# Leaving out covered semaphore waits and placing the bounds' product earlier in a fused attention stage

## The diff under test

In each round, waits of PE and DVE that an earlier wait of the same engine already implies are not made; waits that only the first fill of a kind needs are made at that fill and ahead of the wait on `v_fill`. ACT's two waits ahead of an exponential change places. The fill `b` goes from round 31 to round 29 of the unit before, and ACT's `bias` from step 56 to step 52 (from round 28 to round 26).

```diff
@@ -964,7 +964,7 @@
             for at, f in zip(KQ_AT, [("k", u + 1, c) for c in range(8)] + [("q", u + 1, c) for c in range(8)]):
                 R[first + at].insert(0, f)
                 R[first + at + 1].append(("s" + f[0], f[1], f[2]))
-            R[first + 31].append(("b", u + 1))
+            R[first + 29].append(("b", u + 1))
         if u // 2 + 1 < NU // 2:
             for at, j in zip(V_AT, range(8 * (u % 2), 8 * (u % 2) + 8)):
                 R[first + at].insert(0, ("v", u // 2 + 1, j))
@@ -1178,12 +1178,19 @@
     def fill(f):
         i = NFILL[f]
         bank = half_bank(K, f)
+        if f[0] == "k" and f[2] == 0:
+            e.wait_ge(K.w_qk, f[1] + 1)
+        if f[0] == "v" and f[2] == 0:
+            e.wait_ge(K.w_v, f[1] + 1)
+        if f == OUTS[0] + (0,):
+            e.wait_ge(K.w_o, 16)
+        if f[0] == "o" and f[1] == 0 and f[3:] == (0, 0):
+            e.wait_ge(K.ohl_in, 16 * (f[2] + 1))
         if f in BEFORE:
             e.wait_ge(K.v_fill, NFILL[BEFORE[f]] + 1)
         if f[0] in ("k", "q"):
             _, u, c = f
             m0 = 128 if f[0] == "k" else 0
-            e.wait_ge(K.w_qk, u + 1)
             for kg in range(G):
                 m = e.matmul(out=bank, lhsT=K.wqk_b[:, u % 2, kg, m0:m0 + 128], rhs=K.xn[:, kg, (u // 8) * 2048 + c * 256:(u // 8) * 2048 + (c + 1) * 256],
                              start=(kg == 0), stop=(kg == G - 1))
@@ -1201,17 +1208,13 @@
                              start=True, stop=True, is_transpose=True, skip_group_check=True)
         elif f[0] == "v":
             _, g, j = f
-            e.wait_ge(K.w_v, g + 1)
             for kg in range(G):
                 m = e.matmul(out=bank, lhsT=K.xn[:, kg, (g // 4) * 2048 + j * 128:(g // 4) * 2048 + (j + 1) * 128], rhs=K.wv_b[:, g % 2, kg, :],
                              start=(kg == 0), stop=(kg == G - 1))
         else:
             _, b, c, ob, q = f
             at = slice(ob % 2 * 512 + q * 256, ob % 2 * 512 + q * 256 + 256)
-            e.wait_ge(K.w_o, 16)
-            if b == 0:
-                e.wait_ge(K.ohl_in, 16 * (c + 1))
-            else:
+            if b == 1 and (ob, q) == (0, 0):
                 e.wait_ge(K.v_fill, NFILL["t", NU - 1, c] + 1)
             for kg in range(G):
                 heads = K.ohl[:, kg, tok(ob // 2)] if b == 0 else K.xn[:, kg, c * TC + ob // 2 * 128:c * TC + (ob // 2 + 1) * 128]
@@ -1225,7 +1228,8 @@
         if n % 8 == 0 and s == 0:
             e.wait_ge(K.kx_sw[u % 2], 32 * (u // 2 + 1))
             e.wait_ge(K.qx_sw[u % 2], 32 * (u // 2 + 1))
-        wait(e, K.a_ex, t - 2)
+        if t % 2 or t < 4:
+            wait(e, K.a_ex, t - 2)
         for half in range(2):
             rows = slice(64 * half, 64 * half + 64)
             lay = (h + half) % 2
@@ -1239,7 +1243,8 @@
         u, h = n // 8, n % 2
         if s == 0:
             wait(e, K.v_att, n)
-        e.wait_ge(K.a_ex, t + 1)
+        if t % 2 or t == 64 * NU - 2:
+            e.wait_ge(K.a_ex, t + 1)
         for half in range(2):
             jb = 2 * s + half
             for i in range(4):
@@ -1292,22 +1297,28 @@
         u, c, h = n // 8, (n // 2) % 4, n % 2
         if t % 64 == 0:
             e.wait_ge(K.v_fill, NFILL["b", u] + 1)
-        if t % 64 == 56 and u + 1 < NU:
+        if t % 64 == 52 and u + 1 < NU:
             bias(u + 1)
+        wait(e, K.p_av, t - 3)
         e.wait_ge(K.p_sim, t + 1)
-        wait(e, K.p_av, t - 3)
         e.activation(out=K.sexp[:, t % 4, :], in_=K.pbH[t % 3][:, 0:1024], func=AF.Exp, bias=K.ebs[:, u % 2, 4 * h + c:4 * h + c + 1]).then_inc(K.a_ex, 1)
 
 
 def dve_attn(K, e):
+    made = [0]
+
     def evict(f):
-        i = NFILL[f]
         bank = half_bank(K, f)
-        e.wait_ge(K.p_fill, MADE[f])
+        if f[0] in ("k", "q") and f[2] == 0:
+            wait(e, K.p_sim, 64 * (f[1] - 1))
+        if f[0] == "v" and f[2] == 0:
+            wait(e, K.p_av, 64 * (2 * f[1] - 2))
+        if MADE[f] > made[0]:
+            e.wait_ge(K.p_fill, MADE[f])
+            made[0] = MADE[f]
         if f[0] in ("k", "q"):
             _, u, c = f
             x = (K.kx if f[0] == "k" else K.qx)[:, u % 2, 0, c * 256:(c + 1) * 256]
-            wait(e, K.p_sim, 64 * (u - 1))
             if f[0] == "k":
                 e.tensor_copy(out=x, in_=bank).then_inc(K.v_fill, 1)
             else:
@@ -1333,7 +1344,6 @@
             e.tensor_scalar(out=K.ebs[:, f[1] % 2, :], in0=bank[:, 0:8], scalar1=-1.0, scalar2=None, op0=ALU.mult).then_inc(K.v_fill, 1)
         elif f[0] == "v":
             _, g, j = f
-            wait(e, K.p_av, 64 * (2 * g - 2))
             e.tensor_copy(out=K.va[:, g % 2, j, :, :, 0:64], in_=bank.rearrange("p (r h c) -> p r h c", r=2, h=2)).then_inc(K.v_fill, 1)
         elif f[0] == "t":
             _, u, c = f
```

## The program it belongs to

```python
xn = layernorm(x)
# attention of layer 1
h = xn / norm(xn) * 1024 ** 0.5 * (gamma + 1)
q, k, v = split_heads(h @ w_qkv)             # 16 heads, 64 each, 2048 tokens
attn = softmax((q * 64 ** -0.5) @ k.T, axis=-1)
out = (attn @ v).merge_heads() @ w_out
# result of the layer
x = x + out + (xn @ (ternary(weight) * alpha).T + bias)
```

## The kernel as it stood

| | |
|---|---|
| median of 3 timed runs | 2613.36 us (2555.72 to 2689.18) |
| the profiled execution's own time | 2544.89 us |
| its span (slowest core; all cores 2518.2 to 2543.1) | 2543.1 us |
| PE busy | 2087.9 us (82%) |
| ACT busy | 1524.3 us (60%) |
| DVE busy | 916.8 us (36%) |
| L1299, the exponentials | 1024 of 1115 ns, 1071.1 us busy, 119.5 us idle before them |
| L1233 / L1246 / L1188 / L1206, PE busy | 326.6 / 343.4 / 266.6 / 130.3 us |
| first and last exponential start | 1314.5 and 2512.4 us |

### Its profile

How to read it: one execution, slowest core, us unless ns; L and a number is a source line. 1 busy time by engine, 2 the same in 40 slices (tenths; PEclk the granted TensorE clock), 3 DMA queues, 4 the chain that set the end, 5 groups by cost and what they waited for, 6 DMA issues and landing times.

```text
span 2543.1 us, 57768 instructions; the slowest of 8 cores (2518.2 to 2543.1 us)
## 1 busy us (share of the span) xinstructions
PE 2087.9 (82%) x20706; PEld 1287.8 (51%) x20706; DVE 916.8 (36%) x2029; ACT 1524.3 (60%) x1595; POOL 601.1 (24%) x702
## 2 busy tenths in 40 slices
PE   0227999999848999847798888888889999999988
PEld 0223444444424445423366666656656666666667
DVE  3336333333312321168952332223323333333323
ACT  1454333333102222256639999999999999998973
POOL 2331111111034444233222222121212212111100
PEclk9998999999979999979999999999999999999999
DMA  9666788888687687679941111121112122222235
GB/s 191 223 228 81 116 141 140 142 141 134 142 278 245 209 218 222 183 239 285 291 133 41 43 52 41 41 60 33 51 34 85 53 77 85 76 68 58 61 105 179
DMA packets 148732, 332.20 MB, mean 131 GB/s; under 512 B 25687, under 2 KB 74839, under 8 KB 144494
## 3 DMA queue, kind: packets, MB, share of 16 engines
q0 software_dynamic: 36224, 127.03, 25.8%
q1 hardware_dynamic: 100718, 180.51, 22.6%
q10 hardware_dynamic: 11520, 20.98, 2.2%
HBM read 396.56 MB, written 117.51 MB: 202 GB/s over the span
## 4 chain that ended last, share of the span: by engine, by line
PE 68%; DMA 10%; DVE 7%; issue 6%; ACT 6%; DVEq 3%; SPq 0%; POOL 0%; ACTq 0%; POOLq 0%
PE pbH L1188 10%; PE pbH L1233 10%; PE pbH L758 9%; PE pbH L1246 9%; PE pbH L1206 5%; PE pbH L1218 5%; PE pbH L615 4%; PE pbH L575 4%; DMA wsl<-wb,widx 4%; DMA xt<-x 4%; PE pbH L604 4%; ACT sexp L1299 3%; PE pbH L619 2%; DVE x1r L905 1%; DVE qw L697 1%
## 5 line engine op out<-in xcount | busy, mean ns | idle before, releaser
L1299 ACT ACTIVATE sexp<-pbH,ebs 128x1024 bf16<-128x1024 f32 x1024 | 1071.1, 1115 | 119.5 <-PE pbH L1233 96.2
L1246 PE MATMUL pbH<-va,sexp 128*128 128x65 bf16 x8192 | 343.4, 194 | 21.0 <-DVE att L1366 14.7
L1233 PE MATMUL pbH<-qx,kx 64*128 64x512 bf16 x2048 | 326.6, 387 | 35.5 <-ACT sexp L1299 34.1
L1246 PEld LDWEIGHTS pbH<-va,sexp 128*128 128x128 bf16 x8192 | 316.5, 98 | 53.8 <-issue 42.6
L758 PE MATMUL pbH<-wsl,xgT 128*128 128x512 bf16 x1280 | 300.1, 390 | 42.0 <-DMA wsl<-wb,widx 37.9
L1188 PE MATMUL pbH<-xn,wqk_b 128*128 128x256 bf16 x2048 | 266.6, 274 | 27.8 <-issue 21.0
L771 ACT CAST yb<-pbH 128x1024 bf16<-128x1024 f32 x80 | 81.0, 1012 | 329.6 <-PE pbH L758 329.6
L1188 PEld LDWEIGHTS pbH<-xn,wqk_b 128*128 128x128 bf16 x2048 | 182.5, 97 | 149.9 <-issue 130.3
L758 PEld LDWEIGHTS pbH<-wsl,xgT 128*128 128x128 bf16 x1280 | 123.8, 100 | 185.3 <-issue 58.9
L1107 POOL TENSOR_TENSOR sqs<-kx 128x256 bf16<-128x256 bf16 x128 | 78.3, 612 | 544.0 <-DVE kx L1312 542.2
L785 DVE COPY xgT<-pbH 128x1024 bf16<-128x1024 bf16 x80 | 55.3, 692 | 295.3 <-PE pbH L745 295.3
(11 more groups left out here) (200 smaller groups left out, 2591.0 us busy)
## 6 DMA issues: line engine op xcount, KB each, us to landing
xt<-x SPq DMA_DIRECT2D x64, 512.0 KB, 7.6
wb<-Wr POOLq DMA_DIRECT2D x16, 2048.0 KB, 25.1
yd<-yb ACTq DMA_DIRECT2D x80, 256.0 KB, 3.4
x1d<-xt SPq DMA_DIRECT2D x32, 512.0 KB, 20.0
x1p<-x1d SPq DMA_DIRECT2D x32, 512.0 KB, 8.6
x1f<-x1r SPq DMA_DIRECT2D x32, 512.0 KB, 6.7
xr<-x1f SPq DMA_DIRECT2D x64, 256.0 KB, 3.4
out<-xo SPq DMA_DIRECT2D x64, 256.0 KB, 2.2
```

The lines of the kernel that those rows point to most:

```text
L1233: m = e.matmul(out=K.pb[2 * (t % 3) + half][:], lhsT=K.kx[rows, u % 2, lay, jb * 128:(jb + 1) * 128], rhs=K.qx[rows, u % 2, lay, c * TC:(c ...
L1246: m = e.matmul(out=K.pb[6][:, i * 66:i * 66 + 65], lhsT=K.sexp[:, t % 4, half * 512 + i * 128:half * 512 + (i + 1) * 128], rhs=K.va[:, (u ...
L1299: e.activation(out=K.sexp[:, t % 4, :], in_=K.pbH[t % 3][:, 0:1024], func=AF.Exp, bias=K.ebs[:, u % 2, 4 * h + c:4 * h + c + 1]).then_inc( ...
```

## A guess before measuring

In the attention, PE was taken to bound rounds with key, query or value fills, ACT the others. Terms of 28, 11 and 2 us summed to 41 us off about 2550; the forecast was 2520 us, between 2485 and 2590.

## Measured

New time over old: 0.969, so faster.

The changed kernel takes 2469.68 us in the median of 10 runs (2464.24 to 2635.09), the kernel before 2551.3 us (2541.91 to 2757.07, 10 runs). The ratio is 0.969 with a 95% interval of 0.967 to 0.971: 79 us faster. Disturbed runs are left out of every ratio here, while the medians and ranges hold all runs. The profiled execution took 2462.77 us.

The account below looks back on a forecast made before the run.

Parts of the forecast that it names:

- the sign: Whole kernel: faster, with chances of 0.36 for over 2% faster, 0.60 for within 2%, 0.04 for over 2% slower.
- ACT's exchange: Exponentials after a late `sim`: start some 0.06 us sooner; PE mostly sets the pace there, so 2 us counted.
- the gap before a fill: PE before fills: satisfied waits on DVE and PE leave the chain, 0.12 of 0.17 us each, 28 us in all.
- the bound: First exponential of a unit: its 13.0 us wait in 11 cases mostly goes, 11 us counted over 15 units.
- A satisfied wait costs only behind a late one: Attention waits: most left-out ones bring nothing; one behind the last-met wait costs about 0.06 us, for PE an estimate.
- at no added cost: ACT's earlier `bias`: its small operations again come before full rounds, as before, so nothing added.
- The strongest way to the other side, a lower granted clock: Denser PE gets a lower clock; the stage gains nothing or loses a few us: 2565 us, no separate chance given.

## Afterwards

### Why the prediction had the sign right and the size wrong

The main cause of the outcome: in two of three key, query or value rounds PE stood idle for 0.17 us before its next fill, at the end of a chain in which DVE and then PE took a satisfied wait behind the one that was met last. With every wait kept and only the order changed, so that the late wait stands last, the kernel was already 49 us faster (ratio 0.9808, 0.9781 to 0.9835) of the 79 us in all. All of the gain lies between the first and the last start of an exponential, the stage, which was 1197.9 us and is 1118.6 us; steps 0 to 47 of a unit are its rounds with key, query or value fills, and steps 48 to 63 those without. The left-out and exchanged waits without the earlier bound gave 60 us (ratio 0.9765), the bound made earlier alone gave 22 us (ratio 0.9914). The prediction named the chain and the wait for the bound, and counted 28 us, 11 us and 2 us for ACT's exchange, 41 us in all. Two of its terms failed in size: the gap before a fill and the bound. For the bound it also put ACT's small operations at nothing.

**A satisfied wait costs only behind a late one.** Right as far as the fill rounds show it: with all waits kept but put ahead of the late one, steps 0 to 47 of the first 15 units took 769.6 us, with the covered ones left out 767.1 us, before 814.2 us. The rival that each wait costs its recorded 0.051 us wherever it stands fits the total deceptively well: 1628 fewer waits on PE in the trace are 83 us. It was excluded by the kernel with every wait kept and reordered, which is 49 us faster.

**The gap before a fill, 28 us.** The mechanism held: last product of a round's fills, two moves by DVE, next fill. This term failed in its size. The step read "PE's `w_qk` or `w_v` behind `v_fill` should cost the same, an estimate", 0.06 us like DVE's. In the traces DVE's extra wait costs 0.07 us (its start after the last product falls from 0.174 to 0.106 us) but PE's costs 0.11 us (weight load after DVE's end, 0.222 to 0.115 us). Both together are the whole gap of 0.17 us and not 0.12. Steps 0 to 47 of the first 15 units, where these gaps lie, lost 43.2 us in the change (814.2 to 771.0), and 16 rounds in each of 15 units times 0.17 us are 41. With PE's waits alone reordered the stage lost 32.9 us, with DVE's alone 18.1 us. The trace of the kernel before held a hint: PE's load came 0.23 us after DVE's end, and DVE's own two-wait start only 0.17 us after PE's. It could not show what PE's second wait costs, since no start of PE with one wait was set beside it.

**Only the fill gaps were counted for the waits.** Without the earlier bound, the left-out and exchanged waits also shortened steps 48 to 63 by 8.1 us and the last unit by 3.9 us; the order alone gave 5.7 and 2.2 us of this. The prediction looked at the pieces that the view of waits called issue before key, query and value fills. The output fills and the start of a head have the same pattern: there PE's load followed DVE's last operation of the head before by 0.22 us, and by 0.12 us once the second wait was left out. How the 12 us divide among these places was not measured.

**The bound, 11 us.** It measured 22 us by itself. Two things were missed. First, the prediction read 13.0 us of waiting for the bound and counted 11. With the small operations' 6.8 us taken off the 21.8 us by which the stage became shorter, about 15 us are left for the product's earlier place, a difference of two runs and not a run of its own. Most of it lies in units 8 to 14, where the last exponential of a unit and the first of the next were 3.2 to 3.5 us apart and are 1.1 us apart after the change. Second, the prediction said that the earlier `bias` comes "at no added cost"; it is in fact a gain. ACT's three small operations took 0.83 us at step 56, where ACT was the limit. Ahead of step 52 ACT stands idle for 0.66 us, since PE waits for the end of a head, so in the first eight units they are nearly free there. Moving them alone gave 6 us (ratio 0.9977, 0.9963 to 0.9992). The boundary in the kernel before, with the first exponential of a unit held until DVE has written the bound:

```profile
2122.91 0.61 PE L1233 MATMUL pbH<-qx,kx 64*128 64x512 bf16 x4
...
2125.23 0.16 DVE L1333 TENSOR_SCALAR ebs<-pbH 128x8 f32<-128x8 f32 x1
...
2125.59 3.12 ACT L1299 ACTIVATE sexp<-pbH,ebs 128x1024 bf16<-128x1024 f32 x3 [2.13 <-DVE ebs L1333]
...
2126.85 0.39 PE L1233 MATMUL pbH<-qx,kx 64*128 64x512 bf16 x2 [1.25 <-ACT sexp L1299]
```

In the kernel after the bound is written while the unit before still runs, and the exponentials go on over it:

```profile
2062.09 23.51 ACT L1304 ACTIVATE sexp<-pbH,ebs 128x1024 bf16<-128x1024 f32 x22 [0.17 <-PE pbH L1237]
...
2065.97 0.16 DVE L1344 TENSOR_SCALAR ebs<-pbH 128x8 f32<-128x8 f32 x1
```

**ACT's exchanged waits, 2 us.** The size of one, 0.06 us, was right: an exponential that waits for its scores starts 0.10 us after them with the exchange and 0.16 us without. The kernel with the waits of all three engines reordered has a stage 1.5 us shorter than the sum of PE's and DVE's orders gives, which is no more than the cores of one profile agree among themselves, so the term is neither shown nor excluded.

**The strongest way to the other side, a lower granted clock.** It did not come: the mean granted clock of the cores was 0.968 to 0.974 and is 0.974 to 0.980. It rose with the place of ACT's small operations. With them at step 52 the clock was 1.00 in each 100 us from 1400 to 1900 us, in three kernels; with them at step 56 it was 0.97 or 0.98 in all but one of these stretches, in five kernels, the denser ones with the reordered or left-out waits among them. From 1400 to 1500 us (window, length, busy us of PE, PEld, DVE, ACT and POOL, granted clock, DMA share, GB/s) PE is busier at full clock. Before, then after:

```profile
1400.00:1500.00 100.00, 90.05 (x1221) 62.99 (x1219) 32.03 (x93) 92.94 (x92) 18.77 (x28) 0.98 0.17 47
```

```profile
1400.00:1500.00 100.00, 95.39 (x1308) 66.91 (x1304) 34.42 (x100) 98.38 (x99) 24.25 (x35) 1.00 0.17 47
```

**The time and range.** 2550 us less 41 would have been 2509 us; the forecast of 2520 us in a range of 2485 to 2590 us leaned to the slow side for the spread of the timed runs, and so away from the result. The result of 2469.68 us lies below the range. With the terms as measured in the stage, 59.3 us for the waits and 21.8 us for the bound, the sum is 81 us beside the 79 us of the change, so no further cause is needed.

### What to carry to other kernels

Where an engine makes several waits in a row, put the one that is met last at the end. In the fill rounds here satisfied waits ahead of it cost next to nothing, and one behind it 0.07 to 0.11 us on every pass of a chain that sets the pace. Add up such latencies from end to start on each engine by itself, since they differ. Put an engine's small, movable work where it idles already, and give a product that the next unit needs a place a few steps ahead of its first use.

### What the runs showed of the hardware

- A wait is an instruction of its own in the trace: 0.051 us on PE, 0.021 on DVE, 0.017 on ACT. The cost of one behind a late wait was larger: 0.107 us on PE, both before a fill and at the start of a head, 0.068 us on DVE and 0.054 us on ACT. The Trainium skill, "Perfetto Trace Analysis", section "Per-engine timelines", says that for an instruction the sequencer handles alone the profile reports only its execution, not the wait nor what follows until the next one is fetched. The trace agrees in so far as the record of 0.051 us is about half of PE's cost; what the other half is, no run shows.
- In the first eight units the granted clock fell from 1.00 to the lower of its two levels (0.51 from 1606 to 1609 us of the kernel before) after PE had stood idle for 1.07 us behind ACT's small operations and had been busy for 1.54 of 3 us. In the three kernels with these operations at step 52 PE has no such pause there and the clock no such fall.
- Where ACT sets the pace, PE's next product starts 0.14 us after the end of the exponential that it waits for, before and after the change alike, and PE is mostly idle for 0.26 to 0.28 us before it. This idle time is of an engine that is not the limit there.
